# The node stages of a two-layer graph network: layer 0 as slots of one 128-row block, layer 1 written out node-major

**Trace summary.** The page is one execution under the profiler, slowest core; times in us unless marked ns, Lnnn a source line. Parts: engine busy times, 40 slices in busy tenths (PEclk is TensorE's granted clock), DMA queues, the critical chain, the costliest instruction groups (busy, mean ns, idle before and its releaser), DMA issues. The chain is left out here.

```text
span 3710.6 us, 83127 instructions
## 1 busy us (share of the span) xinstructions
PE 3084.3 (83%) x22887; PEld 2328.5 (63%) x22887; DVE 2624.0 (71%) x8388; ACT 2270.1 (61%) x8796; POOL 2125.7 (57%) x2187
## 2 busy tenths in 40 slices
PE   7499999999999662899945589898988989664998
PEld 5266666666666452799934366666666666443998
DVE  5388887878787554444445588888888888784777
ACT  3267676766767321333312589888898888432766
POOL 3677777777774245566611777777777775122000
PEclk9699999989999555899978799999999999655999
DMA  7655555555553532322257655555555553232222
GB/s 176 142 139 136 141 135 140 133 141 133 140 133 76 193 121 70 89 77 80 81 166 220 151 147 147 139 141 143 138 145 138 145 139 86 69 104 72 62 69 65
DMA packets 534193, 460.37 MB, mean 124 GB/s; under 512 B 315091, under 2 KB 457041, under 8 KB 533771
## 3 DMA queue, kind: packets, MB, share of 16 engines
q0 software_dynamic: 90400, 250.88, 24.3%
q1 hardware_dynamic: 443371, 204.63, 22.1%
HBM read 378.90 MB, written 76.27 MB: 123 GB/s over the span
## 5 line engine op out<-in xcount | busy, mean ns | idle before, releaser
L1134 DVE TENSOR_TENSOR acc<-acc,ps 128x384 f32 x1664 | 901.9, 542 | 119.2 <-PE ps L1159 78.7
L867 POOL DMA_INDIRECT e1g<-rows,srcE x832 | 834.8, 1003 | 259.5 <-issue 250.6
L867 POOL DMA_INDIRECT e0g<-rows,srcE x832 | 808.9, 972 | 261.4 <-issue 248.7
L1146 ACT ACTIVATE e1msg<-e1g,e1wt 128x32 f32<-128x32 f32 x4160 | 903.8, 306 | 47.4 <-PE ps L1159 46.8
L1146 ACT ACTIVATE e0msg<-e0g,e0wd 128x64 f32<-128x64 f32 x2704 | 687.1, 334 | 79.7 <-PE ps L1159 65.7
L1158 PE MATMUL ps<-e1onehot,e1msg 128*128 128x128 f32 x3328 | 590.7, 301 | 75.4 <-DVE e1msg L1108 34.6
L1158 PE MATMUL ps<-e0onehot,e0msg 128*128 128x128 f32 x3328 | 626.9, 314 | 8.6 <-issue 2.3
L1158 PEld LDWEIGHTS ps<-e1onehot,e1msg 128*128 128x128 f32 x3328 | 450.8, 196 | 181.9 <-DVE acc L1134 110.0
L1158 PEld LDWEIGHTS ps<-e0onehot,e0msg 128*128 128x128 f32 x3328 | 466.7, 203 | 118.2 <-issue 64.3
L1159 PE MATMUL ps<-e0onehot,e0wt 128*4 128x128 f32 x1664 | 335.5, 285 | 0.0
L1159 PE MATMUL ps<-e1onehot,e1wt 128*8 128x128 f32 x1664 | 332.7, 283 | 0.0
(11 more groups left out here) (347 smaller groups left out, 4978.2 us busy)
## 6 DMA issues: line engine op xcount, KB each, us to landing
e0relrow<-rel_rows SPq DMA_DIRECT2D x52, 512.0 KB
e1relrow<-rel_rows SPq DMA_DIRECT2D x52, 512.0 KB
ex_xs<-xs SPq DMA_DIRECT2D x56, 257.0 KB
e0g<-rows,srcE POOLq DMA_INDIRECT x832
e0edw<-edst SPq DMA_DIRECT2D x832, 3.0 KB
e1g<-rows,srcE POOLq DMA_INDIRECT x832
e1edw<-edst SPq DMA_DIRECT2D x832, 6.0 KB
t_ya<-yab SPq DMA_DIRECT2D x24, 512.0 KB, 7.9
```

The costliest lines, as they stand in the source:

```text
L867: nc.gpsimd.indirect_dma_start(g[:, u, j, :], None, k.rows, bass.IndirectOffsetOnAxis(ap=row, axis=0),).then_inc(S(f"gathered{u}"), 16)
L1134: nc.vector.tensor_tensor(window, window, aggr[j % NSLOT], ALU.add).then_inc(S("added"), 1)
L1146: last = nc.scalar.activation(msg[:, j % NSLOT, h * DH:(h + 1) * DH], g[:, u, j, h * DH:(h + 1) * DH], ACT.Copy, scale=weight(u, j)[:, h, :])
```

**Timings so far.**

| what | us |
|---|---|
| time, median of three runs (3703.28 to 3706.4) | 3703.53 |
| the profiled execution: its own time | 3712.39 |
| the profiled execution: its span | 3710.6 |
| layer-0 node stage, first VectorE work after the edges to the last scatter issued | about 1223 to 1446 |
| layer-1 node stage, first reciprocal to the last copy into `acc` | 3177.5 to 3367.6 |
| PE busy, whole span | 3084.3 (83%) |
| DVE busy | 2624.0 (71%) |
| ACT busy | 2270.1 (61%) |
| POOL busy | 2125.7 (57%) |

**Computes.**

```python
# layer 0: the node stage divides the summed messages, adds x, normalises, and routes
x = x + segment_sum(ft[src] * ex * dist) / segment_sum(ex)      # 4 heads of 64
xn = layernorm(layernorm(x)) * gamma + beta
logits = xn @ Wr + br                                           # 8 experts
top_vals, top_idx = top_k(logits, 2)        # each row goes to two experts, in a sorted table
# layer 1: divides, ELU, adds x, normalises; the mean of the rows is wanted too
x = x + elu(segment_sum(ft[src] * ex) / segment_sum(ex))        # 8 heads of 32
y = layernorm(x)
logits1 = mean(y, axis=0) @ Wr1 + br1
```

**Modification.** Layer 0: the work of all engines is written as slots, one 128-row block a slot. In slot i TensorE turns in block i+2, makes the logits of the block that was normalised a slot earlier, turns back the block normalised in this slot, and counts; VectorE divides block i, takes the statistics of block i-1, does one of the pieces of a group's routing (ten steps in `ROUTE_STEPS`), and normalises one block. A block is normalised five slots after it was divided. The rows and matrices of the count are in 16 bits. PSUM holds four turned-in blocks in place of three.

Layer 1: `nodes(k, 1, ...)` is replaced by `nodes1`, written out without loops, with groups of eight blocks of 128 nodes. The sums are turned to nodes on partitions first and divided there, as in layer 0. The ELU is `max(v, exp(-relu(-v)) - 1)` with two passes of ScalarE and one of VectorE. GpSimd adds x and sums the rows for the mean; ScalarE copies the turned-back rows straight into `acc`.

```diff
+N1GROUP = 8
 XRING = 4
 TRING = 3
 X0RING = 3
+ROUTE_STEPS = (0, 3, 6, 8, 10)
+ROUTE_SLOTS = len(ROUTE_STEPS) - 1
+COUNT_AT = 1
...
+            k.ysum = k.sb("ysum", [P, D])
+            k.stage(nodes1)
...
+    block_of = [(g, b) for g in range(NGRP) for b in range(len(sizes[g]))]
+    NBLK = len(block_of)
+
+    norm_of, routed_of = {}, {}
+    for g in range(NGRP):
+        for b in range(len(sizes[g])):
+            norm_of[max([first_block[g + 1] + 1] + [i + 1 for i in norm_of])] = (g, b)
+        routed_of[max([max(norm_of) + 2] + [i + ROUTE_SLOTS for i in routed_of])] = g
+    SLOTS = max(routed_of) + ROUTE_SLOTS
...
-        before = k.sb("n0before", [P, P])
-        all_ones = k.sb("n0ones", [P, P])
+        before = k.sb("n0before", [P, P], BF16)
+        all_ones = k.sb("n0ones", [P, P], BF16)
...
-        both = k.sb("n0both", [P, GROUP + 1, E])
-        both_tail = k.sb("n0both_tail", [P, GROUP + 1, E])
+        both = k.sb("n0both", [P, GROUP + 1, E], BF16)
+        both_tail = k.sb("n0both_tail", [P, GROUP + 1, E], BF16)
...
+        psX = [ps[:, q, 0:D + H] for q in range(4)]
+        psY = [ps[:, 4 + q, 0:KD * P].rearrange("p (h n) -> p h n", h=KD) for q in range(2)]
+        psL = [ps[:, 6 + q, 0:GROUP * E].rearrange("p (b e) -> p b e", e=E) for q in range(2)]
...
-                def logit(g):
-                    pe.wait_ge(S("yt"), first_block[g + 1])
-                    if g >= 2:
+                def logit(g, b):
+                    m, n = first_block[g] + b, sizes[g][b]
+                    pe.wait_ge(S("yt"), m + 1)
+                    if b == 0 and g >= 2:
                         pe.wait_ge(S("logit"), g - 1)
                     pe.sem_inc(S("pause"), 1)
-                    for b, n in enumerate(sizes[g]):
-                        for h in range(KD):
-                            last = nc.tensor.matmul(psL[g % 2][0:n, b, :], yt[:, g % 2, h, b * P:b * P + n], wr[:, h, :], start=(h == 0), stop=(h == KD - 1))
+                    for h in range(KD):
+                        last = nc.tensor.matmul(psL[g % 2][0:n, b, :], yt[:, g % 2, h, b * P:b * P + n], wr[:, h, :], start=(h == 0), stop=(h == KD - 1))
                     last.then_inc(S("logit_ps"), 1)
...
-                for b in range(len(sizes[0])):
-                    turn_in(0, b)
+                turn_in(*block_of[0])
+                turn_in(*block_of[1])
                 pe.wait_ge(S("consts"), 16 * len(consts))
-                for g in range(NGRP):
-                    ahead = range(len(sizes[g + 1])) if g + 1 < NGRP else []
-                    for b in ahead[:3]:
-                        turn_in(g + 1, b)
-                    for b in range(len(sizes[g])):
-                        turn_back(g, b)
-                    logit(g)
-                    for b in ahead[3:]:
-                        turn_in(g + 1, b)
-                    if g:
-                        count(g - 1)
-                count(NGRP - 1)
+                for i in range(SLOTS):
+                    if i + 2 < NBLK:
+                        turn_in(*block_of[i + 2])
+                    if i - 1 in norm_of:
+                        logit(*norm_of[i - 1])
+                    if i in norm_of:
+                        turn_back(*norm_of[i])
+                    if i - COUNT_AT in routed_of:
+                        count(routed_of[i - COUNT_AT])
...
+                ends = {first_block[g + 1]: g for g in range(NGRP)}
+                for i in range(SLOTS):
+                    if i in ends:
+                        root(ends[i])
+                    if i in norm_of:
+                        scaled(*norm_of[i])
+                        rows_again(*norm_of[i])
+                    if i + 1 in routed_of:
+                        logit(routed_of[i + 1])
...
-                for g in range(NGRP):
-                    normalise(g)
-                    routing = route_steps(g - 1) if g else []
-                    ahead = node_steps(g + 1) if g + 1 < NGRP else []
-                    for steps in ahead:
-                        for step in steps:
-                            step()
-                        for step in routing[:1]:
-                            step()
-                        del routing[:1]
-                    if ahead:
-                        aggregate(g + 1)
-                    for step in routing:
-                        step()
-                for step in route_steps(NGRP - 1):
-                    step()
-
-
-def nodes(k, layer, xin, xout):
-
-
-
-
-    nc, a, H = k.nc, k.a, HEADS[layer]
-    t = f"n{layer}"
-    S = lambda name: k.sem(f"{t}_{name}")
+                ends = {first_block[g + 1]: g for g in range(NGRP)}
+                invert_den(*block_of[0])
+                for i in range(SLOTS):
+                    if i + 1 < NBLK:
+                        invert_den(*block_of[i + 1])
+                    if i < NBLK:
+                        divide(*block_of[i])
+                    if 0 <= i - 1 < NBLK:
+                        stats(*block_of[i - 1])
+                    if i in ends:
+                        aggregate(ends[i])
+                    for r, g in routed_of.items():
+                        if 0 <= i - r < ROUTE_SLOTS:
+                            for step in route_steps(g)[ROUTE_STEPS[i - r]:ROUTE_STEPS[i - r + 1]]:
+                                step()
+                    if i in norm_of:
+                        normalise(*norm_of[i])
...
+def nodes1(k):
+
+    nc, H = k.nc, HEADS[1]
+    DH = D // H
+    S = lambda name: k.sem(f"n1_{name}")
+    groups = row_groups(N, N1GROUP)
+    NGRP = len(groups)
+    sizes = [[P] * full + [tail] * (tail > 0) for row, full, tail in groups]
+    first_block = [sum(len(s) for s in sizes[:g]) for g in range(NGRP + 1)]
+    block_of = [(g, b) for g in range(NGRP) for b in range(len(sizes[g]))]
+    NBLK = len(block_of)
+    size = lambda m: sizes[block_of[m][0]][block_of[m][1]]
+    MSG = 6
+
+    VAR, NORM, BACK = 5, 7, 8
+    last_of = {first_block[g + 1] - 1: g for g in range(NGRP)}
+    back_at = {}
+    for m in range(NBLK):
+        back_at[max([first_block[block_of[m][0] + 1] - 1 + BACK] + [i + 1 for i in back_at])] = m
+    SLOTS = max(back_at) + 1
...
+        psX = [ps[:, q, 0:D + H] for q in range(4)]
+        psY = [ps[:, 4 + q, 0:KD * P].rearrange("p (h n) -> p h n", h=KD) for q in range(3)]
+        heads = lambda ap: ap.rearrange("p (h d) -> p h d", h=H)
...
+                for g in range(3):
+                    load(g)
+                for g in range(NGRP):
+                    sp.wait_ge(S("sum"), first_block[g + 1])
+                    sp.dma_start(rows_of_group(k.x3, g), tile_of_group(xb[:, g % 3], g)).then_inc(S(f"kept{g % 3}"), 16)
+                    sp.wait_ge(S("y"), first_block[g + 1])
+                    sp.dma_start(rows_of_group(k.y3, g), tile_of_group(y[:, g % 2], g)).then_inc(S(f"stored{g % 2}"), 16)
+                    if g + 3 < NGRP:
+                        sp.wait_ge(S(f"kept{g % 3}"), 16 * (g // 3 + 1))
+                        load(g + 3)
...
+                def turn_in(m):
+                    n = size(m)
+                    if m >= 4:
+                        pe.wait_ge(S("msg"), m - 3)
+                    for h in range(KD):
+                        nc.tensor.transpose(psX[m % 4][0:n, h * P:(h + 1) * P], k.acc[:, h, m * P:m * P + n], k.ident[:, :])
+                    nc.tensor.transpose(psX[m % 4][0:n, D:D + H], k.acc[0:H, KD, m * P:m * P + n], k.ident[0:H, 0:H]).then_inc(S("turned_in"), 1)
+
+                def turn_back(m):
+                    n, (g, b) = size(m), block_of[m]
+                    pe.wait_ge(S("y"), m + 1)
+                    if m >= 3:
+                        pe.wait_ge(S("yt"), m - 2)
+                    pe.sem_inc(S("pause"), 1)
+                    for h in range(KD):
+                        last = nc.tensor.transpose(psY[m % 3][:, h, 0:n], y[0:n, g % 2, b, h * P:(h + 1) * P], k.ident[0:n, 0:n])
+                    last.then_inc(S("turned_back"), 1)
+
+                turn_in(0)
+                turn_in(1)
+                for i in range(SLOTS):
+                    if i + 2 < NBLK:
+                        turn_in(i + 2)
+                    if i in back_at:
+                        turn_back(back_at[i])
...
+                def exps(m):
+                    n, q = size(m), m % MSG
+                    act.wait_ge(S("msg"), m + 1)
+                    if m >= MSG:
+                        act.wait_ge(S("elu"), m - MSG + 1)
+                    nc.scalar.activation(ex[0:n, q, :], msg[0:n, q, :], ACT.Relu, scale=-1.0).then_inc(S("neg"), 1)
+                    act.wait_ge(S("neg"), m + 1)
+                    nc.scalar.activation(ex[0:n, q, :], ex[0:n, q, :], ACT.Exp, scale=-1.0).then_inc(S("exp"), 1)
+
+                def root(g):
+                    u, n, nb = g % 3, sizes[g][0], len(sizes[g])
+                    act.wait_ge(S("var"), g + 1)
```

(249 more changed lines are left out.)

307 lines of the change are left out of this document (10 added, 297 removed).

**Forecast.** Layer 0's node stage was taken as bound by a serial round with no engine full, layer 1's by a nearly full VectorE. 3703 - 54 (layer 0) - 74 (layer 1) gives 3575 us, between 3545 and 3608.

**Effect.** New time over old: 0.9693, so faster.

The changed kernel takes 3591.54 us (median; 3590.61 to 3592.45) beside 3704.97 us of the kernel before in the same comparison: ratio 0.9693, 95% interval 0.9681 to 0.9706, that is 113.4 us faster. The prediction was 3575 us, between 3545 and 3608.

The account below looks back on a forecast made before the run.

Parts of the forecast that it names:

- 54 and 74: Gains in us forecast for the node stages of layer 0 (54) and layer 1 (74).
- GpSimd sat idle 6.78 us a group: Layer 0's node stage: GpSimd waits 6.78 us of each 16.7 us group until VectorE hands over the next row numbers.
- the pace of 11.2 us a group: Layer 0's node stage: 2.8 us a slot, 11.2 us per group of four blocks, 5.5 us less for each of twelve groups.
- the 12 us that the prediction set aside for filling and draining: Layer 0's node stage: longer fill and drain, 62 slots for 49 blocks, give back about 12 of 66 us gained.
- The counts: Layer 0's routing: their second line holds TensorE 1.85 us a group; in 16 bits about a quarter was expected.
- GpSimd become the longest: Layer 1's node stage: one more addition of about 750 ns a block makes GpSimd longest, about 1.95 us a block.
- the forecast of the stage's work, 114 us: Layer 1's node stage: 51 slots at 1.95 us, 12 draining at 1.0 and 3 us of filling make 114 us.
- the prediction's own sum: Layer 1's node stage: about 190 us before, 114 us after, gain given as 74 us.
- The rival that did not come: Both node stages: lags too short, slots at 4.2 and 3.3 us, kernel about 3765 us; chance of slower 0.03.

**Why the prediction was right in the total, and where its steps missed.**

The kernel became 113 us faster for two reasons: in layer 1's node stage VectorE, the fullest engine, has about 106 us of work in place of 173, which with shorter waits makes 84 us; and in layer 0's node stage a group of four blocks takes 13.1 us in place of 16.7, which makes 31. The time fell inside the range, 16.5 us above the forecast of 3575 us. Both stages became shorter, as forecast, by 31 and 84 us where 54 and 74 were forecast: 23 us too few and 10 too many, so part of the nearness of the total is luck.

**Layer 0: the cause of the gain was named rightly.** The prediction said that GpSimd sat idle 6.78 us a group because routing, counting, normalising and logits made one serial round, and that lags (each step some slots behind the one it needs) would spread it. The groups start every 13.1 us on average in place of 16.7. That the count was a link of the round is shown by shortening it alone: with nothing but the counts in 16 bits the kernel before became 20 to 22 us faster, its stage 22.0 us shorter and its groups 14.7 us long, although TensorE was idle a third of that stage. That the slots bring the gain without shorter counts is shown by the opposite: with the slots kept and the counts back in 32 bits the stage was 30.4 us shorter than before, and the time only 1.5 us above the changed kernel. So 22.0 and 30.4 us alone make 31.1 together; the gains don't add. What each took away is read from VectorE's waits over the stage. Those for blocks that TensorE turns in, 57.6 us before, stayed at 57.5 with short counts alone and fell to 1.7 with the slots and 32-bit counts. Those for the counts, 29.2 us before, fell to 5.1 with short counts alone but only to 19.2 with the slots and 32-bit counts, so the lags did not take a long count off VectorE's path; in that run it waited 2.3 us for scatters in place of 18.4.

**Layer 0: the pace of 11.2 us a group failed.** The step took TensorE's 9 to 10 us, GpSimd's 10.2 us of scatters and the handoffs as the only limits. It left out that a buffer of normalised rows is free only when its scatter has landed, in the trace 3.2 to 5.0 us after the last issue ended. With three buffers VectorE waited 18.4 us in five waits, and the groups took about 11.4 and 15 us by turns. Twelve groups at 3.6 us less are 43; less the 12 us that the prediction set aside for filling and draining (not measured apart), that is the 31 us measured, so the miss of 23 lies in the pace. With a fourth buffer these waits were gone, a group took 11.3 to 11.9 us, the stage fell from 212.2 to 195.9 us and the kernel by 0.39%. The old order never met this limit: at 16.7 us a group no wait for a scatter stands among VectorE's in its trace. The forecast of 54 us is nearly met with four buffers (243.3 - 195.9 = 47.4).

**The counts** were put at a quarter of their 1.85 us; they measured 0.25, about a seventh.

**Layer 1: the gain was close, the engine named as its pace only half right.** The main cause of the 84 us is that VectorE, which bound the stage before (busy for 83 us of the 100 from 3250 to 3350), has less to do: about 106 us of work in place of 173. Of the 67 us less, 31 are the reciprocals; 37 come from four wide passes a block (84.8 us) that became two (48.1 us), as ScalarE and GpSimd took over the others. Two runs test parts of this. Leaving out nearly all of the reciprocals over 8 partitions in the kernel before, with a constant in their place, made it 27 to 30 us faster, about a third of the gain, the rest of their 40 us turning into a wait for the load of x that they had hidden. Putting one pass a block, the addition of x, back on VectorE in the changed kernel cost about 21 us; part of that is a longer normalising beside GpSimd's sums, which then ran in a row. Writing the old loops out brought nothing (ratio 0.9999). The remaining gain, from the old passes between TensorE and VectorE that spread the reciprocal, was read from the traces alone (VectorE's waits of 24.5 us for the spreading are gone) and not tried by itself.

The prediction had GpSimd become the longest, with 1.95 us a block all through. That step failed for the stage as a whole: VectorE is still the fuller engine, with 106 us of work beside GpSimd's 77. In steady slots GpSimd does set 1.56 us, and with its addition moved to VectorE such a slot took 1.40. But VectorE adds, once per eight blocks, a normalising of 3.11 us, and waits 2.2 us for an ELU input behind two table loads of ScalarE of 1.28 us each; with them a group takes 16.85 us, 2.1 a block. That the forecast of the stage's work, 114 us, met 110.6 (3139.5 to 3250.1) is therefore in part luck. The gain is 10 us above the forecast: 3.4 of it are these, 2 the prediction's own sum (190 less 114 is 76 and not 74), 1.8 lie at the start of the stage, since no constant has to be loaded first any more, and 2.9 on the way from the last work to the next stage's first matmul, for a reason that the runs do not show.

**The rival that did not come.** A full round per slot would have made a slot 4.2 us in layer 0 and 3.3 in layer 1; they took 3.3 and 2.1.

**What to carry to other kernels.**

When a serial round is spread over slots, follow each buffer to the transfer that frees it, landing included: the ring that was deep enough at the old pace may be the new limit, and one buffer more was worth 14 us here. Two cures of the same round need not add (22.0 and 30.4 us alone, 31.1 together), as the next limit takes over, here the ring of three buffers: cost them together and not one by one. Work moved to GpSimd is not free for VectorE: count where both run at once. Spreading it over slots in which VectorE works on PSUM or takes its statistics, the passes that kept their length here, was not tried.

**What the runs showed of the hardware.**

VectorE and GpSimd hold each other up. In the changed kernel the ELU pass, with two inputs from SBUF, took 0.41 us when GpSimd was idle and 0.90 in slots in which it added, and GpSimd's own sum took 0.72 alone and 0.91 there; the normalising, one input from SBUF, took 0.40 alone, and 0.94 as the median when GpSimd's eight sums ran beside it. The statistics (0.415) and the division from PSUM (0.366) stayed the same with the addition on either engine. The Trainium skill, "SBUF — State Buffer", section "Who interferes with whom", states that VectorE and GpSimd share a pair of ports, that an instruction of VectorE with two SBUF inputs contends with a GpSimd one that reads SBUF, that `tensor_scalar` can take both ports too in some modes, and that the one that issues first holds the pair for its whole instruction while the other waits. The trace agrees: the ELU that started at 3202.28, 0.10 us after an addition of GpSimd, ended at 3203.18, 0.28 us after the end of that addition at 3202.90.

A reciprocal costs by its columns and hardly by its partitions: 8 columns took 0.19 us on 1 partition as on 128, 49 columns on 128 partitions 0.47, and 625 columns on 8 partitions 4.04, so that the 50000 denominators fell from 40.4 to 9.1 us by turning them first.
